# Turning split queries and keys by products in fp32r instead of fp32 transposes, two transformer layers on one core

### Which function is being tuned?

```python
# layer 0, causal
q, k, v = split(x @ Wqkv.T)
dots = einsum('bhid,bhjd->bhij', q, k) * scale
out  = einsum('bhij,bhjd->bhid', softmax(where(causal, -inf, dots)), v) @ Wout.T + bout
# layer 1: self attention, then attention of its output over two past states
scores  = einsum('bhsd,bhtd->bhst', q, k) * SCALE;  output = lin(merge(softmax(scores) @ v), Wo, bo)
rq, rk, rv = lin(output, Wrq, brq), lin(past, Wrk, brk), lin(past, Wrv, brv)
rctx = softmax(einsum('bhsd,pbhtd->pbhst', rq, rk) * SCALE) @ rv
output = output * (1 - gate) + rctx.mean(p) * gate
```

### Which lines change?

The turns of queries, keys and past keys (`kT`, `qT`, `qbT`, `pastK`) become ordinary products with a unit matrix in fp32r. `QK` and `kst` are declared fp32r, and a copy `identr` of the unit matrix in fp32r is made by ScalarE at the start. In `halves` the high part is no longer masked with integer arithmetic but written by a copy that rounds to fp32r. The row of ones for the biases becomes the first two rows of `onesM`. All other turns stay as they are. `halves` is also what `mcol`, `rq` and `pastkv` call.

```diff
-        ones2 = sb("ones2", [2, 128], F32R)
+        identr = sb("identr", [128, 128], F32R)
...
-        onesM = sb("onesM", [128, 128])
+        onesM = sb("onesM", [128, 128], F32R)
+        ones2 = onesM[0:2, :]
...
-        QK = [sb(f"QK{i}", [128, 4, QKW]) for i in range(2)]
+        QK = [sb(f"QK{i}", [128, 4, QKW], F32R) for i in range(2)]
...
-        kst = at("kst", [128, 4, 512], F32, outs0)
+        kst = at("kst", [128, 4, 512], F32R, outs0)
...
+                    act.wait_ge(ld["id"], 16)
+                    e.activation(identr[:, :], ident[:, :], ACT.Copy).then_inc(identr_done, 1)
...
+            def turn_split(src):
+
+                pe.wait_ge(identr_done, 1)
+                for t in range(4):
+                    ins = nc.tensor.matmul(bank(ph)[:, t * 128:(t + 1) * 128], src(t),
+                                           identr[:, :], start=True, stop=True)
+                ins.then_inc(misc_full, 1)
...
-                    turn(lambda t: QK[k % 2][:, t, 512 + g * 128:512 + (g + 1) * 128])
+                    turn_split(lambda t: QK[k % 2][:, t, 512 + g * 128:512 + (g + 1) * 128])
...
-                    turn(lambda t: QK[k % 2][:, t, g * 128:(g + 1) * 128])
+                    turn_split(lambda t: QK[k % 2][:, t, g * 128:(g + 1) * 128])
...
-                    turn(lambda t: kst[:, t, g * 128:(g + 1) * 128])
+                    turn_split(lambda t: kst[:, t, g * 128:(g + 1) * 128])
...
             def halves(hi, lo, src):
-                step(e.tensor_scalar(hi.bitcast(I32), src.bitcast(I32), HI, None, ALU.bitwise_and))
+
+                step(e.tensor_copy(hi, src))
                 settle()
-                return e.tensor_tensor(lo, src, hi, ALU.subtract)
+                return e.tensor_tensor(lo, src, hi.bitcast(F32), ALU.subtract)
```

More of the change, by code:

```diff
@@ L685, in program @@
         dve_step, pool_step = sem("dve_step"), sem("pool_step")
+        identr_done = sem("identr_done")
         z_qk, z_v, z_kbd, z_ones, z_zero = sem("z_qk"), sem("z_v"), sem("z_kbd"), sem("z_ones"), sem("z_zero")
@@ L850, in clear_qk @@
                 k4 = QK[i][:, :, 512:1024].rearrange("p t (h r) -> p t h r", r=32)
-                e.memset(q4[:, :, :, 24:32], 0.0)
-                e.memset(k4[:, :, :, 26:32], 0.0)
-                return e.memset(k4[:, :, :, 24:26], -1.0)
+                e.memset(q4[:, :, :, 24:32].bitcast(F32), 0.0)
+                e.memset(k4[:, :, :, 26:32].bitcast(F32), 0.0)
+                return e.memset(k4[:, :, :, 24:26].bitcast(F32), -1.0)
             def clear_va(i):
@@ L871, in _ @@
                     e.memset(half, -0.5)
-                    e.memset(ones2[:, :].bitcast(F32), 1.0).then_inc(z_ones, 1)
                     e.memset(zero[:, :], 0.0).then_inc(z_zero, 1)
-                    e.memset(onesM[:, :], 1.0).then_inc(z_ones, 1)
+                    e.memset(onesM[:, :].bitcast(F32), 1.0).then_inc(z_ones, 1)
                 elif what == "clear":
@@ L889, in _ @@
                     e.tensor_copy(k4[:, :, :, 0:8], k4[:, :, :, 8:16])
-                    e.memset(q4[:, :, :, 24:28], 0.0).then_inc(qk_copied, 1)
+                    e.memset(q4[:, :, :, 24:28].bitcast(F32), 0.0).then_inc(qk_copied, 1)
                 elif what == "rq":
@@ L933, in _ @@
                     e.memset(RV[:, :, :, :], 0.0)
-                    e.memset(kst[:, :, :], 0.0).then_inc(pool_step, 1)
+                    e.memset(kst[:, :, :].bitcast(F32), 0.0).then_inc(pool_step, 1)
                     steps += 1
@@ L938, in _ @@
                         e.memset(kst[:, 2 * c:2 * c + 2, :].rearrange("p t (h r) -> p t h r", r=32)
-                                 [:, :, :, 24 + 2 * c:26 + 2 * c], -1.0)
+                                 [:, :, :, 24 + 2 * c:26 + 2 * c].bitcast(F32), -1.0)
                     e.memset(RV[:, 0:2, :, 8:9], 1.0)
@@ L1122, in project @@
                 pe.wait_ge(brow_done, 1)
-                nc.tensor.matmul(bank(ph)[:, :].rearrange("p (t n) -> p t n", t=4), ones2[:, :],
+                nc.tensor.matmul(bank(ph)[:, :].rearrange("p (t n) -> p t n", t=4), ones2,
                                  brs[bias].unsqueeze(1).broadcast_to([2, 4, 128]), start=True, stop=False)
@@ L1161, in _ @@
                         pe.wait_ge(brow_done, 1)
-                        nc.tensor.matmul(bank(ph)[:, 0:384], ones2[:, :], brs["qkv"], start=True, stop=False)
+                        nc.tensor.matmul(bank(ph)[:, 0:384], ones2, brs["qkv"], start=True, stop=False)
                     nc.tensor.matmul(bank(ph)[:, 0:384], hT[:, t * 128:(t + 1) * 128], wqkv[l][:, :],
@@ L1287, in _ @@
                     nc.tensor.matmul(bank(ph)[:, 0:8 * ROWS[g]], tri[:, :], flat2, start=True, stop=True)
-                    pe.wait_ge(z_ones, 2)
-                    nc.tensor.matmul(bank(ph)[:, 8 * ROWS[g]:16 * ROWS[g]], onesM[:, :], flat2, start=True,
+                    pe.wait_ge(z_ones, 1)
+                    nc.tensor.matmul(bank(ph)[:, 8 * ROWS[g]:16 * ROWS[g]], onesM[:, :].bitcast(F32), flat2, start=True,
                                      stop=True).then_inc(misc_full, 1)
@@ L1341, in _ @@
                     pe.wait_ge(ld["wrkv"], 16)
-                    nc.tensor.matmul(bank(ph)[:, 0:256], ones2[:, :], brs["rkv"], start=True, stop=False)
+                    nc.tensor.matmul(bank(ph)[:, 0:256], ones2, brs["rkv"], start=True, stop=False)
                     nc.tensor.matmul(bank(ph)[:, 0:256], hT[:, t * 128:(t + 1) * 128], wrkv[:, :], start=False,
```

### What does the profiler show before the change?

One profiled execution on the slowest core, in us unless ns is written; L12 is line 12 of the kernel. 1 busy time (PEld: TensorE's weight loads), 2 busy tenths in 40 slices (PEclk: granted clock), 3 DMA queues, 4 the chain that ended last, 5 costly groups with the idle time before them and its releaser, 6 DMA issues.

```text
span 1159.0 us, 17007 instructions
## 1 busy us (share of the span) xinstructions
PE 986.3 (85%) x5908; PEld 637.8 (55%) x5908; DVE 830.0 (72%) x2236; ACT 535.9 (46%) x811; POOL 229.1 (20%) x342
## 2 busy tenths in 40 slices
PE   3789999977767669899999999999999775989972
PEld 2455565544667435455555555554555332989972
DVE  5788888974765697667888688868777851776663
ACT  0245464534443125566656565666666343332220
POOL 5122223326112431000000100001000152111253
PEclk8699999988979769999999999999999877999996
DMA  3223530001112100200000000000330012112121
GB/s 101 71 60 90 143 83 19 20 10 38 48 34 61 42 18 19 51 19 5 1 10 19 10 1 1 19 20 1 103 115 1 0 37 64 36 33 67 38 71 53
DMA packets 57085, 47.25 MB, mean 41 GB/s; under 512 B 7078, under 2 KB 46246, under 8 KB 57000
## 3 DMA queue, kind: packets, MB, share of 16 engines
q1 hardware_dynamic: 42552, 34.29, 10.6%
q0 software_dynamic: 3072, 6.30, 1.9%
q10 hardware_dynamic: 11376, 5.58, 1.6%
HBM read 22.55 MB, written 14.16 MB: 32 GB/s over the span
## 4 chain that ended last, share of the span: by engine, by line
PE 60%; DVE 23%; issue 5%; POOL 3%; DMA 2%; DVEq 2%; ACT 2%; another core or an unknown queue 2%; SPq 1%; POOLq 0%; ACTq 0%
PE ring L1191 14%; PE pv L1230 12%; PE st L1208 11%; PE ring L1117 6%; PE ring L1330 3%; DVE ring L1508 3%; PE st L1317 3%; PE st L1323 2%; DVE M L1511 2%; PE ring L1163 2%; PE ring L1128 2%; DVE QK L1375 2%; PE st L1310 2%; DVE M L1504 1%
## 5 line engine op out<-in xcount | busy, mean ns | idle before, releaser
L1030 ACT ACTIVATE Et<-st 128x1024 f32<-128x1024 f32 (+3 forms) x384 | 345.6, 918 | 232.7 <-PE st L1208 217.5
L1191 PE MATMUL ring<-Kbd,Qa 128*128 128x512 f32 (+3 forms) x512 | 203.9, 441 | 45.5 <-DVE M L1508 17.1
L1511 DVE TENSOR_REDUCE M<-ring 128x1 f32<-128x512 f32 x256 | 166.0, 685 | 56.4 <-PE ring L1191 55.4
L1504 DVE TENSOR_REDUCE M<-ring 128x2 f32<-128x512 f32 x256 | 164.9, 684 | 38.6 <-PE ring L1191 38.2
L1191 PEld LDWEIGHTS ring<-Kbd,Qa 128*128 128x128 f32 x512 | 96.8, 200 | 140.4 <-DVE M L1511 47.9
L1208 PE MATMUL st<-Qb,Kbd 128*128 128x512 f32 (+3 forms) x512 | 151.4, 379 | 0.0
L1508 DVE CUSTOM_DVE_ANT_0 ring<-ring,maskw 128x128 f32<-128x128 f32 (+3 forms) x256 | 121.9, 508 | 30.2 <-PE ring L1191 27.9
L1230 PE MATMUL pv<-Et,Va 128*32 128x512 f32 (+3 forms) x1024 | 121.6, 534 | 2.8 <-POOL Et L918 2.8
L1191 PE MATMUL ring<-RKbd,Qa 128*128 128x512 f32 x256 | 106.3, 456 | 9.6 <-DVE M L1504 8.8
L1208 PEld LDWEIGHTS st<-Qb,Kbd 128*128 128x128 f32 x512 | 90.3, 193 | 36.6 <-ACT Et L1030 22.0
L1117 PE MATMUL ring<-ident,QK 128*128 128x128 f32 x512 | 84.4, 291 | 15.3 <-POOL QK L890 7.9
(11 more groups left out here) (201 smaller groups left out, 1250.3 us busy)
## 6 DMA issues: line engine op xcount, KB each, us to landing
Kbd<-Ksb SPq DMA_DIRECT2D x128, 64.0 KB, 2.0
Yd<-Yt ACTq DMA_DIRECT2D x76, 64.0 KB
W<-in_L0W SPq DMA_DIRECT2D x16, 256.0 KB, 4.0
Xs<-Xd SPq DMA_DIRECT2D x16, 256.0 KB, 3.0
L1W<-in_L1W SPq DMA_DIRECT2D x2, 2048.0 KB, 11.3
Xd<-zero SPq DMA_DIRECT2D x7, 512.0 KB, 3.5
x<-in_x SPq DMA_DIRECT2D x4, 256.0 KB, 6.9
RKbd<-Ksb SPq DMA_DIRECT2D x16, 64.0 KB, 2.0
```

The costliest lines, as they stand in the source:

```text
L1030: e.activation(Et[s % 4][:, :, q0:512], st[s % 2][:, :].rearrange("p (j n) -> p j n", j=2)[:, :, q0:512], ACT.Exp, scale=SCALE).then_inc(e ...
L1191: ins = nc.tensor.matmul(bank(ph)[:, 0:n], Qa[u % 2][:, t * 128:(t + 1) * 128], kb[:, j, 0:n], start=True, stop=True)
L1504: e.tensor_reduce(M[i][:, t, j, :], bank(ph)[:, :].rearrange("p (two n) -> p two n", two=2), AX.X, ALU.max).then_inc(mx_red, 1)
L1511: e.tensor_reduce(M[i][:, t, j, 0:1], bank(ph)[:, 0:n], AX.X, ALU.max).then_inc(mx_red, 1)
```

### How fast was the old version?

| | before |
|---|---|
| median of 3 executions | 1160.5 us (1160.12 to 1166.05) |
| profiled execution, its own time | 1161.13 us |
| its span | 1159.0 us |
| TensorE products busy | 986.3 us (85%) |
| TensorE weight loads busy | 637.8 us (55%) |
| VectorE busy | 830.0 us (72%) |
| ScalarE busy | 535.9 us (46%) |
| GpSimd busy | 229.1 us (20%) |
| chain that ended last: TensorE, VectorE | 60%, 23% |
| mean granted TensorE clock | 0.93 of full speed |

### What was expected?

The prediction took the kernel, where changed, as bound by TensorE with VectorE close behind; 132 groups of turns saving about 3 us, with no change from the copies, gave 1160.5 - 3 = 1157.5 us, range 1146 to 1165.

### What happened to the run time?

The edit hardly moved the run time (+0.49%).

The kernel became slower: 1168.81 us (median of 14 executions) against 1163.2 us before on the same chips, a ratio of 1.0049 with a 95% interval of 1.0036 to 1.0062, about 5.7 us. That lies above the predicted range of 1146 to 1165 us. One of the 14 executions of the changed kernel took 1791.08 us, at full clock and for a reason that no record shows; it is left out of the ratio as a slow one. The profiled execution has a span of 1164.6 us.

What follows compares the result with a forecast made beforehand.

Steps and rivals of the forecast that it cites:

- The step on the products and their loads: Turns of queries and keys: products end about 52 ns sooner, loads 48 ns later; four cost 0.39 us, not 0.46.
- The sum of 3 us in its favour: TensorE turns: 132 groups of four each keep 0.02 to 0.03 us after the next load, about 3 us faster.
- The starting point: Whole kernel before the change: taken as 1160.5 us, from which the forecast subtracted 3 us.
- The rounding copy and the unit matrix: VectorE copy takes the same time as the 423 ns masking pass; ScalarE's extra copy at the start is off the path.
- The strongest way to the other side: TensorE: 512 unhidden loads, 48 ns longer, add 25 us; half on the chain, about 1172 us; slower by over 0.5%: 0.15.

### Why was the prediction wrong?

**The main cause.** With the products TensorE is granted the full clock for less of the time, 0.9223 of full speed against 0.9302 on the same chip (and 0.9243 against 0.9311 between two other measurements). That is 17 to 20 us more at half clock (1.2 instead of 2.4 GHz), and the kernel is 5.7 to 7.3 us slower: about 0.35 us for each us at half clock. That half clock by itself costs time is seen without the turns. In a second trace of the changed kernel the clock fell once for 3.4 us in a dense stretch, over instructions of which none is such a turn, and the same work took 1.6 us longer than in the first trace (0.5 us for each us would be the whole of the lost speed). And where executions of one and the same kernel are compared (157 in ten sets), those with more half clock are slower by 0.23 us for each us (standard error 0.03). By this rate, an estimate, 17 to 20 us account for 3.9 to 4.6 us of the 5.7 to 7.3 us; the rest is not placed.

Across the variants time and clock go together: with the products in the first 8 units of layer 1 and for the past keys alone, 9 us more half clock and 2.8 parts in a thousand of time; in layer 0 alone, 6 us and 1.5; in the last 24 units of layer 1 alone, 2 us and 1.1. The three parts add up to 5.4 in a thousand, the whole change measured 4.9 and 5.7; each part is known to about 1.5 in a thousand only.

**That the cost lies in places, not in every turn.** 92 of the 132 groups of turns lie in two stretches at full clock. From 60 to 240 us (37 groups) the stage takes 179.9 to 180.0 us in five traces with fp32 transposes there and 180.0 to 180.1 us in the two with products in which the clock did not drop; from 530 to 905 us (55 groups) 374.8 to 375.1 us in five traces with fp32 transposes there and 375.2 to 375.4 us in three with products. So these 92 cost some tenths of a microsecond together. At half clock the turns themselves don't take longer either: their ends are 213 ns apart with fp32 transposes and with products alike. The product behind a group does, 533 to 534 instead of 427 to 428 ns in the widest such cases; 8 to 13 groups of a trace lie wholly at half clock, so that this is worth at most 1.4 us, an estimate, and may be part of what is not placed. The remaining time is lost in the stages with half clock: in the first 60 us (about 31 us at half clock with fp32r turns in layer 0, 20 to 27 us without) and from 385 to 530 us (38 to 44 us against 31 to 38 us, 147.3 to 149.5 us against 144.9 to 148.4 us); single traces of both kinds overlap there, so these shares are rough. By executions, the 28 groups at the thin start of layer 1 cost 2.8 us and the last 56 groups 0.7 us by the medians.

**The step on the products and their loads was right in the main.** The prediction said that each product would end about 52 ns sooner and each load about 48 ns later, and that a full stream of four would be set by the loads at 0.06 + 3 x 0.11 us, 0.39 us in place of 0.46. Measured: loads 192 against 141 ns; in the second half of layer 1 a first gap of 61 ns and 112 ns for the others, 395 ns in place of 437. In the dense stretch of layer 0 the first gap is 113 ns, and four products take 447 ns in place of 460.

**The sum of 3 us in its favour was mis-sized.** It let each of 132 groups keep 0.02 to 0.03 us after the next load. They keep nothing: the instruction behind a group takes 48 to 51 ns more, against 42 ns saved in the second half of layer 1 and 13 ns in layer 0. The starting point was low too: the 1160.5 us that the 3 us were taken from was the median of three executions, and 14 gave 1163.2 us. So of the 11.3 us between forecast and measurement 2.7 are the starting point, 3 the gain that did not come, and 5.6 the loss.

**The rounding copy and the unit matrix were judged rightly.** 423 ns for the copy as for the masking pass, and with both but without the products the kernel took 1161.11 us against 1161.24 us of the kernel before.

**The step that failed** is that the sum counted instructions at full clock only: it put the change's effect on the granted clock at nothing, without a reason. The mean granted clock of 0.93 stood in the table before, and the prediction never asked what new instructions do to it. The runs showed 17 to 20 us more at half clock in its place. The strongest way to the other side that it named, weight loads that are nowhere hidden and give 1172 us, comes near the measured time for a reason that the runs refute: in the dense stretch from 530 to 905 us, with 55 of the 132 groups, the longer loads added at most 0.6 us.

**What stays open.** Why the products lower the clock is not shown. Each lasts 50 ns less from start to end than the fp32 transpose it replaces (220 against 270 ns at the least), with nearly the same spacing (112 against 109 ns), and its weight load lasts 51 ns more; no run separates the two. With transposes of fp32r data, which also last 220 ns but have loads of 140 ns and a spacing of 65 to 86 ns, 7 us were added at half clock instead of 17 to 20. Nor did any run set the clock by itself. The Trainium skill, in "TensorE: Matmul & The Clock Gate", Part 4 on transposes, says that full clock does not engage for work in transpose mode, which does not count as busy in the same way; by that rule ordinary products in its place should, if anything, have raised the clock. The measured clock went the other way, from 0.9302 to 0.9223, and the measurement decides.

### What carries over to other kernels?

When the mean granted clock is below full, a change of TensorE's instructions in stretches where it is thinly used can have a second price, the clock, as it had here; read it as the mean over a dozen executions, since two traces of the same kernel differed by 3 us in span and by 10 us at half clock. To tell such a cost from a cost per instruction, make the change in the dense part alone and in the thin part alone and compare. For turning data that is already fp32r, the transpose with fp32r operands was the better replacement: a ratio of 0.9981 to the kernel before, where products gave 1.0049.

### What was not expected of the hardware?

- For the same fp32r tiles the weight load lasts 192 ns ahead of an ordinary product and 140 ns ahead of a transpose. The successive ends of a stream of four at full clock are 112 ns apart with products, 65 to 86 ns with fp32r transposes and 109 ns with fp32 transposes.
- With fp32 turns the dense stretch from 60 to 240 us never fell to half clock in five traces; with fp32r turns in it, it did so in two of four, for 3.4 us each, and the instructions under the drop took 1.4 and 1.6 us longer.
